# Biased attention of a Perceiver block: bias in sevenths of a head, loaded two heads ahead, and the softmax steps dealt out anew over the engines

## The chip, the cores and the metric

The kernel runs on one core of a Trainium2 chip. The metric is the time of one execution on the device, in microseconds (us): before the change 1890.73 us as the median of 3 runs, from 1882.70 to 1890.92. The core has the engines TensorE (PE; its weight loads are written PEld), VectorE (DVE), ScalarE (ACT), GpSimd (POOL) and SyncE (SP), which here only issues DMAs. SBUF is the memory on the chip with 128 partitions; PSUM has 8 banks of 512 floats per partition, into which PE writes and which POOL cannot reach.

## The reference

A chain of layers works on 128 rows of 256 values (x). The layer that is changed is a cross attention of 16 heads of 16 values over a context of 12544 rows, with a full bias in float32:

```
q = norm(x) @ Wq.T          # 128 rows x 16 heads x 16
k = ctx @ Wk.T              # 12544 rows x 16 heads x 16
v = ctx @ Wv.T
s[h] = q[h] @ k[h].T / 4 + bias[h]       # 128 x 12544 per head
p[h] = softmax(s[h], over the 12544)
out[h] = p[h] @ v[h]                      # 128 x 16
z = norm(x) + concat(out) @ Wo.T
```

The bias is 16 x 128 x 12544 floats, 102.8 MB, and is read once. Before this layer stand the products of the context (keys and values of both cross attentions, stored to scratch in HBM), a grouped cross attention without a bias, a small self attention and a stack of six local layers; behind it a feed forward, a recurrence and a layer of experts. None of these is touched.

## The kernel before

Every layer is a stage: a function that writes one instruction list per engine, with semaphores of its own and a barrier of all engines at its end (`Core.run`). The layer in question runs as three stages out of `cross("biased", ...)`: `queries`, `attention` and `project_out`.

The scores of a head are 128 rows by 12544 columns. `attention` cuts them into 14 units (`ch`) of 896 columns, seven blocks of 128. For every unit these steps follow each other:

- `scores` (PE, line 622): two matmuls of 448 columns into a pair of PSUM banks. Queries and keys are each kept as a high and a low part, so the contraction runs over 96 rows: keys of two heads (32 rows) three times, with the queries of the other head set to zero. One load of keys serves two heads.
- `keep` (DVE, line 742): adds the bias, which lies already in the buffer of scores in SBUF, writes the sum over it and takes the maximum of the unit in one pass. A one-element clear of `gate` goes ahead of it (line 741).
- `head_max` (DVE, line 749), once per head: minus the maximum over the 14 units.
- `exp` (ACT, line 695): exponential of the 896 columns in place in SBUF, with minus the maximum as its bias and the sum as a second result.
- `turn` (PE, line 634): seven transposes into two banks.
- `keep_prob`: the transposed probabilities from PSUM to SBUF, four blocks by ACT (line 714), three by DVE (line 757).
- `weigh` (PE, line 646): seven matmuls with the values, into four lanes of 32 partitions; per head `fold` sums up the lanes and `divide` divides by the sum.

PE's list, in the steady part, is for each unit: scores of the unit 16 further on (a head and `LEAD` = 2 units), turn of this unit, weigh of the unit before. There are two buffers of scores of 128 x 12544 floats, one per parity of the head.

SP's list sets when data comes. The bias of head h+2 is loaded in two halves of 3.2 MB (`load_bias`, line 541), each as soon as the transposes of the same half of head h are done. The values of head h+1 come in two halves (`load_v`, line 537), spread over the two row halves of `v_half` by POOL (line 585). The keys of the next two heads come in two column halves, each as three DMAs of 32 partitions (`load_key_tile`, line 370), behind the last scores that read the old ones.

## Time and profile before

| | us |
|---|---|
| median of 3 runs | 1890.73 |
| the profiled execution | 1887.02 |
| its span, first to last instruction | 1885.3 |
| stages `queries`, `attention` and `project_out` in it | 1144.1 to 1750.3 |

The profile comes from one execution. Its span is 1.7 us shorter than the time of that execution, and that time is 3.7 us below the median. The stages of the change take 606 us, about a third. Engines' busy shares over the whole span are 83% for PE, 58% for DVE, 53% for ACT and 9% for POOL, but they are means over stages of very different kinds, so the rows below are all of named stretches. "Idle before" in a group's row is the time for which that engine stood just before those instructions, with what ended it; "issue" there means that nothing was recorded that ended it. A DMA's time to landing runs from its issue until its semaphore is raised, and so includes the time in which it queued behind others. The DMA share is the mean busy share of the 16 DMA engines; GB/s is what they moved.

### The profile page before, as it was taken

The numbers are of one execution on the slowest core, as the hardware profiler recorded it, in microseconds if no ns is written. First come the engines' busy times: TensorE is split into PE (matmuls) and PEld (weight loads), VectorE is DVE, ScalarE is ACT, GpSimd is POOL, SyncE is SP. The second block draws the span as 40 slices with busy tenths as digits, with TensorE's granted clock in tenths as the row PEclk, the third lists the DMA queues.
The fourth block names the chain that finished last, engine by engine and source line by source line (L and its number), as shares of the span: only waits on it lengthen the run. The fifth ranks groups of instructions, "written<-read, shape, count | busy, mean of one in ns | idle before, by whom it ended". The sixth has DMA issues, their size and how long they took to land. (4 is left out here: it accounts for less than half of the span.)

```text
span 1885.3 us, 38316 instructions
## 1 busy us (share of the span) xinstructions
PE 1558.6 (83%) x13805; PEld 1223.7 (65%) x13805; DVE 1097.2 (58%) x2504; ACT 1007.4 (53%) x2044; POOL 168.1 (9%) x201
## 2 busy tenths in 40 slices
PE   6999659999999993488888883878978878979468
PEld 5998537777777772376666763556656656657367
DVE  3434268888888855366645562756757756755240
ACT  4545238888888880233323332456757756758132
POOL 0000011111111101200000000010101110111010
PEclk9999859999999996588998896688989988989689
DMA  5999830105101001423332306889788879772245
GB/s 174 331 305 317 255 86 27 36 26 111 54 27 34 26 10 35 160 92 112 134 133 67 116 18 145 324 275 270 254 296 264 278 276 299 262 265 87 92 158 203
DMA packets 82295, 303.19 MB, mean 161 GB/s; under 512 B 8284, under 2 KB 49376, under 8 KB 74720
## 3 DMA queue, kind: packets, MB, share of 16 engines
q1 hardware_dynamic: 82208, 302.02, 49.4%
q8 instruction: 55, 0.90, 0.2%
q14 instruction: 32, 0.26, 0.0%
HBM read 253.70 MB, written 48.30 MB: 160 GB/s over the span
## 5 line engine op out<-in xcount | busy, mean ns | idle before, releaser
L742 DVE CUSTOM_DVE_ANT_0 biased_scores<-banks,biased_scores 128x896 f32<-128x896 f32 x224 | 242.9, 1087 | 116.9 <-issue 116.1
L734 DVE TENSOR_SCALAR_CACHE_REDUCE gqa_scores<-banks 128x896 f32<-128x896 f32 x224 | 243.9, 1091 | 83.9 <-PE banks L622 82.8
L634 PE MATMUL banks<-ident,biased_scores 128*128 128x128 f32 x1568 | 227.2, 286 | 75.0 <-DVE biased_probT L757 75.0
L634 PEld LDWEIGHTS banks<-ident,biased_scores 128*128 128x128 f32 x1568 | 197.0, 148 | 100.2 <-DVE biased_probT L757 78.7
L695 ACT ACTIVATE biased_scores<-biased_scores,biased_neg_max 128x896 f32<-128x896 f32 x224 | 234.5, 1047 | 25.3 <-DVE biased_neg_max L749 25.3
L695 ACT ACTIVATE gqa_scores<-gqa_scores,gqa_neg_max 128x896 f32<-128x896 f32 x224 | 234.5, 1047 | 19.3 <-DVE gqa_neg_max L749 19.3
L714 ACT COPY biased_probT<-banks 128x512 f32<-128x512 f32 x224 | 131.8, 588 | 178.0 <-PE banks L634 177.3
L634 PE MATMUL banks<-ident,gqa_scores 128*128 128x128 f32 x1568 | 209.6, 273 | 0.0
L634 PEld LDWEIGHTS banks<-ident,gqa_scores 128*128 128x128 f32 x1568 | 184.9, 141 | 20.1 <-issue 3.2
L622 PE MATMUL banks<-biased_keys,biased_q_head 96*128 96x448 f32 x448 | 164.8, 454 | 30.0 <-POOL biased_q_head L578 21.6
L622 PE MATMUL banks<-gqa_keys,gqa_q_head 96*128 96x448 f32 x448 | 157.2, 436 | 23.0 <-POOL gqa_q_head L578 21.1
L714 ACT COPY gqa_probT<-banks 128x512 f32<-128x512 f32 x224 | 131.8, 589 | 68.8 <-PE banks L634 67.9
L646 PE MATMUL banks<-biased_probT,biased_v_half 128*32 128x128 f32 x3136 | 151.5, 292 | 0.4 <-issue 0.4
L646 PE MATMUL banks<-gqa_probT,gqa_v_half 128*32 128x128 f32 x3136 | 142.7, 280 | 0.0
L757 DVE COPY biased_probT<-banks 128x384 f32<-128x384 f32 x224 | 124.1, 554 | 19.1 <-PE banks L634 18.9
L757 DVE COPY gqa_probT<-banks 128x384 f32<-128x384 f32 x224 | 124.0, 554 | 15.1 <-PE banks L634 14.8
L622 PEld LDWEIGHTS banks<-biased_keys,biased_q_head 96*128 96x128 f32 x448 | 74.3, 208 | 80.3 <-issue 40.6
L294 PE MATMUL banks<-ctx_part,wk_part 128*128 128x448 f32 (+1 forms) x504 | 106.9, 370 | 19.0 <-DVE ctx_part L348 17.3
L622 PEld LDWEIGHTS banks<-gqa_keys,gqa_q_head 96*128 96x128 f32 x448 | 70.6, 198 | 69.7 <-DVE gqa_scores L734 42.9
L646 PEld LDWEIGHTS banks<-biased_probT,biased_v_half 128*32 128x32 f32 x3136 | 87.0, 113 | 42.4 <-issue 41.3
L294 PEld LDWEIGHTS banks<-ctx_part,wk_part 128*128 128x128 f32 (+1 forms) x504 | 86.0, 171 | 36.9 <-issue 18.0
L646 PEld LDWEIGHTS banks<-gqa_probT,gqa_v_half 128*32 128x32 f32 x3136 | 82.6, 109 | 37.4 <-issue 37.2
(312 smaller groups left out, 2027.2 us busy)
## 6 DMA issues: line engine op xcount, KB each, us to landing
biased_scores<-in_bias SPq DMA_DIRECT2D x32, 3136.0 KB, 10.6
biased_keys<-keys_scratch SPq DMA_DIRECT2D x42, 784.0 KB, 13.3
keys_scratch<-keys_out SPq DMA_DIRECT2D x56, 448.0 KB, 7.1
loc_wqkv<-in_loc_Wqkv SPq DMA_DIRECT2D x6, 3072.0 KB, 10.1
moe_w<-in_moe_W SPq DMA_DIRECT2D x16, 1024.0 KB, 6.6
values_scratch<-vals_out SPq DMA_DIRECT2D x7, 2240.0 KB, 11.1
ctx_tile<-in_ctxT SPq DMA_DIRECT2D x14, 896.0 KB, 9.9
gqa_v_raw<-values_scratch SPq DMA_DIRECT2D x32, 392.0 KB, 3.1
```

The source lines that it names most:

```text
L294: mm = pe.matmul(c.bank(u)[0:m, 0:HC], wk_part[:, a, k, w0:w0 + m], ctx_part[par][:, b, k, n * HC:(n + 1) * HC], start=(t == 0), stop=(t = ...
L622: mm = pe.matmul(c.sc[ch % 2][:, k, 0:HC], q_head[par][0:KP, :], keys[0:KP, ch * CH + k * HC:ch * CH + (k + 1) * HC], start=True, stop=True)
L634: mm = pe.transpose(c.single[u][:, (b - b0) * S:(b - b0 + 1) * S], s[par][:, col:col + P], c.ident[:, :])
L646: mm = pe.matmul(c.single[2 + par][VW * lane:VW * (lane + 1), 0:S], v_half[ch // HALF][:, (ch % HALF) * BLK + b, :], probT[ch % 2][:, b, : ...
L695: act.activation(part, part, ACT.Exp, bias=neg_max[par][:, 0:1], accum_out=chunk_sum[par][:, ch:ch + 1]).then_inc(exp_ready, 1)
L714: act.copy(probT[ch % 2][:, b0:b1, :], c.single[0][:, 0:(b1 - b0) * S].rearrange("p (b s) -> p b s", s=S)).then_inc(kept_prob[0], 1)
L734: dve.tensor_scalar(dst, src, 1.0, LOWEST, ALU.mult, ALU.max, accum_out=chunk_max[par][:, ch:ch + 1]).then_inc(kept, 1)
L742: dve.tensor_tensor_reduce(dst, src, dst, 1.0, LOWEST, ALU.add, ALU.max, chunk_max[par][:, ch:ch + 1]).then_inc(kept, 1)
L757: dve.tensor_copy(probT[ch % 2][:, b0:b1, :], c.single[1][:, 0:(b1 - b0) * S].rearrange("p (b s) -> p b s", s=S)).then_inc(kept_prob[1], 1)
```

## The change

The layer gets functions of its own: `sided_queries` and `biased_attention` in place of `queries` and `attention`. What they do otherwise:

- **Keys.** They are kept per head, in two row halves: partitions 0 to 47 hold the three parts of one head for context columns 0 to 6271, partitions 64 to 111 the same for columns 6272 to 12543. A unit's two score matmuls contract over 48 rows each, one on either half. The queries are laid out to match. The keys of a head come in six DMAs of 16 partitions each, two heads ahead.
- **Bias.** It is laid out on the host so that each seventh of a head (two units, one of each half, 128 x 1792 floats) is contiguous. Each is one DMA of 917.5 KB with a semaphore of its own, issued as soon as the transposes of those two units of head h are done.
- **Values.** Those of head h come in one DMA; POOL copies them once per head into a buffer with a column of ones, so that the sum of the probabilities falls out of `weigh`.
- **Softmax.** POOL subtracts the maximum in place (128 x 896), PE transposes the result (`A_LEAD` is 16 units, as before), and ACT takes the exponential on the way from PSUM to SBUF, in two pieces of 512 and 384 columns. ACT's pass over SBUF with its sum and DVE's copy of three blocks are gone.
- **Start.** The loads of the first two heads' keys, bias and values are issued from the stage of the queries, on semaphores that outlast it.
- **Loops.** All 16 heads are written out; before, heads 2 to 13 were a loop.

```diff
+def load_slab(c, sp, bias, h, j):
+    sp.dma_start(c.scores[h % 2][:, j, :, :].rearrange("p s r -> p (s r)"), bias[h, j]).then_inc(c.slab_in[h % 2][j], 16)
+
+def load_sided_keys(c, sp, keys_dram, h):
+    half = c.T // 2
+    for side in range(2):
+        for rep in range(3):
+            sp.dma_start(c.sided_keys[h % 2][SIDE * side + rep * HD:SIDE * side + (rep + 1) * HD, :].bitcast(F32),
+                         keys_dram[rep % SPLIT, h * HD:(h + 1) * HD, side * half:(side + 1) * half]).then_inc(c.keys_in[h % 2], 16)
+
+def load_values(c, sp, v_dram, h):
+    sp.dma_start(c.v_raw[h % 2][:, :, :], v_dram[h]).then_inc(c.v_in[h % 2], 16)
...
+def sided_queries(nc, c, name, w_dram, bias, keys_dram, v_dram):
...
+        @block.sync
+        def _(sp):
+            sp.dma_start(wq[:, :, :, :].rearrange("p k h r -> p k (h r)"), w_dram).then_inc(w_in, 16)
+            load_sided_keys(c, sp, keys_dram, 0)
+            for j in range(SLABS):
+                load_slab(c, sp, bias, 0, j)
+            load_values(c, sp, v_dram, 0)
+            load_sided_keys(c, sp, keys_dram, 1)
+            for j in range(SLABS):
+                load_slab(c, sp, bias, 1, j)
+            load_values(c, sp, v_dram, 1)
+            sp.wait_ge(w_in, 16)
...
+def biased_attention(nc, c, name, bias, keys_dram, v_dram):
...
+        @block.sync
+        def _(sp):
+            for h in range(NH - 2):
+                sp.wait_ge(made, UNITS * (h + 1))
+                load_sided_keys(c, sp, keys_dram, h + 2)
+                for j in range(SLABS):
+                    if j == 2:
+                        sp.wait_ge(v_placed, h + 1)
+                        load_values(c, sp, v_dram, h + 2)
+                    sp.wait_ge(turned[1], UNITS * h + 2 * j + 2)
+                    load_slab(c, sp, bias, h + 2, j)
...
+        @block.gpsimd
...
+            for e in range(ALL):
+                h, n = divmod(e, UNITS)
+                if n == 0:
+                    pool.wait_ge(max_ready, h + 1)
+                pool.tensor_scalar(region(e), region(e), neg_max[h % 2][:, 0:1], None, ALU.add).then_inc(lowered, 1)
+                if n == 4 and h + 1 < NH:
+                    place(h + 1)
...
+        @block.tensor
...
+            for a in range(A_LEAD):
+                scores(a)
+            for e in range(ALL):
+                if e + A_LEAD < ALL:
+                    scores(e + A_LEAD)
+                turn(e)
+                if e > 0:
+                    weigh(e - 1)
...
+                act.activation(probT[e % 2][:, b0:b1, :].rearrange("p b s -> p (b s)"), turn_bank[u][:, 0:(b1 - b0) * S], ACT.Exp).then_inc(prob_kept[u], 1)
...
+                dve.tensor_tensor_reduce(part, pair[a % 2][:, :, 0:HALF_RUN], part, 1.0, LOWEST, ALU.add, ALU.max,
+                                         unit_max[h % 2][:, n:n + 1]).then_inc(kept, 1)
...
-        cross("biased", tiled(a["wqD"]), False, c.v_dram[NKV:], 1, a["bias"], c.k2_dram, tiled(a["woD"]), c.xn, c.z)
+        biased("biased", tiled(a["wqD"]), c.v_dram[NKV:], a["bias"], c.k2_dram, tiled(a["woD"]), c.xn, c.z)
```

The list of SP in the stages of the layer, from the weights of the queries on, before the change (the rows end where the loop begins):

```order
130 L395 DMA biased_wq<-in_wqD 128x2x768
131 L370 DMA biased_keys<-keys_scratch 32x12544 x3
132 L378 UNCONDITIONAL_BRANCH
133 L534 UNCONDITIONAL_BRANCH
134 L541 DMA biased_scores<-in_bias 128x6272 x2
135 L537 DMA biased_v_raw<-values_scratch 128x784
136 L541 DMA biased_scores<-in_bias 128x6272
137 L537 DMA biased_v_raw<-values_scratch 128x784
138 L541 DMA biased_scores<-in_bias 128x6272
139 L370 DMA biased_keys<-keys_scratch 32x6272 x3
```

The same stretch of SP's list after the change:

```order
130 L1921 DMA biased_wq<-in_wqD 128x2x1808
131 L1902 DMA biased_keys<-keys_scratch 16x6272 x6
132 L1895 DMA biased_scores<-in_bias 128x1792 x7
133 L1907 DMA biased_v_raw<-values_scratch 128x1568
134 L1902 DMA biased_keys<-keys_scratch 16x6272 x6
135 L1895 DMA biased_scores<-in_bias 128x1792 x7
136 L1907 DMA biased_v_raw<-values_scratch 128x1568
```

The shape behind a DMA is partitions by floats. A load of keys went to 32 partitions and now goes to 16, and there are as many bytes of keys, bias and values per two heads as before; the loads of two whole heads stand ahead of the first wait of the attention.

POOL's list in the attention after the change, from the clearing of the value buffers (`biased_v`) on; `biased_neg_max` is minus the maximum of the head:

```order
119 L2021 MEMSET biased_v 128x98x16 x2
120 L2024 MEMSET biased_v 128x98 x2
121 L2018 COPY biased_v<-biased_v_raw 128x98x16
122 L2030 TENSOR_SCALAR biased_scores<-biased_scores,biased_neg_max 128x896 x5
123 L2018 COPY biased_v<-biased_v_raw 128x98x16
124 L2030 TENSOR_SCALAR biased_scores<-biased_scores,biased_neg_max 128x896 x14
```

POOL had two passes over half the values per head there and a copy of one head's queries; it now has 14 passes of 896 columns and one copy of 1568, and every transpose of PE waits for one of them.

## Rows read from the trace of the kernel before

**Rows 1.** Windows of 510 and 34 us: start:end, length, busy by engine, PEclk, DMA share, GB/s.
```profile
1203.00:1713.00 510.00, 434.26 (x4733) 330.19 (x4732) 332.31 (x878) 334.05 (x629) 57.84 (x44) 0.89 0.83 270
1339.00:1373.00 34.00, 34.00 (x411) 26.09 (x408) 28.16 (x76) 28.52 (x54) 4.00 (x3) 1.00 0.81 255
```

**Rows 2.** Waits, 1203 to 1710 us: who waited <- for whom: us, times, longest.
```profile
ACT biased_probT L714 <- PE banks L634: 175.2, 196, 10.3
DVE biased_scores L742 <- issue: 113.5, 138, 9.1
PE banks L634 <- DVE biased_probT L757: 75.0, 15, 8.1
```

**Rows 3.** Groups by line, 1203 to 1710 us: busy us, mean ns | idle before.
```profile
L742 DVE CUSTOM_DVE_ANT_0 biased_scores<-banks,biased_scores 128x896 f32<-128x896 f32 x204 | 221.7, 1087 | 114.2 <-issue 113.5
L695 ACT ACTIVATE biased_scores<-biased_scores,biased_neg_max 128x896 f32<-128x896 f32 x203 | 212.0, 1045 | 0.0
...
L714 ACT COPY biased_probT<-banks 128x512 f32<-128x512 f32 x204 | 119.7, 587 | 175.9 <-PE banks L634 175.2
L757 DVE COPY biased_probT<-banks 128x384 f32<-128x384 f32 x203 | 112.4, 554 | 4.7 <-PE banks L634 4.5
```

**Rows 4.** DMA issues of the page: count, KB each, median us to landing.
```profile
biased_scores<-in_bias SPq DMA_DIRECT2D x32, 3136.0 KB, 10.6
biased_keys<-keys_scratch SPq DMA_DIRECT2D x42, 784.0 KB, 13.3
keys_scratch<-keys_out SPq DMA_DIRECT2D x56, 448.0 KB, 7.1
...
keys_scratch<-keys_out SPq DMA_DIRECT2D x28, 224.0 KB, 6.8
...
biased_wq<-in_wqD SPq DMA_DIRECT2D x1, 768.0 KB, 6.1
```

**Rows 5.** Windows in which one kind of DMA runs, columns as in rows 1.
```profile
1198.00:1202.00 4.00, 3.32 (x8) 1.61 (x7) 3.59 (x14) 1.44 (x3) 0.37 (x1) 0.50 1.08 458
1218.00:1222.00 4.00, 4.00 (x49) 3.06 (x48) 3.13 (x8) 3.37 (x7) 0.00 (x0) 1.00 0.95 201
1226.00:1230.00 4.00, 4.00 (x49) 3.12 (x48) 1.73 (x5) 3.36 (x8) 0.00 (x0) 1.00 0.98 412
...
125.00:126.00 1.00, 1.00 (x9) 1.00 (x8) 0.00 (x0) 0.43 (x1) 0.00 (x0) 1.00 1.04 176
...
127.00:128.00 1.00, 1.00 (x8) 0.95 (x7) 0.00 (x0) 0.43 (x1) 0.00 (x0) 1.00 1.01 398
```

**Rows 6.** Timeline, start of the layer and two units: start us, us, engine, line.
```profile
1144.57 1.46 SPq L370 DMA_DIRECT2D biased_keys<-keys_scratch  x3
...
1202.81 1.70 PE L634 MATMUL banks<-ident,biased_scores 128*128 128x128 f32 x7
...
1210.34 0.93 PE L634 MATMUL banks<-ident,biased_scores 128*128 128x128 f32 x7
...
1212.28 0.93 PE L634 MATMUL banks<-ident,biased_scores 128*128 128x128 f32 x7
```

**Rows 7.** POOL's groups over the whole span, by shape.
```profile
L893 POOL TENSOR_SCALAR_AFFINE_SELECT rel_scores<-rel_scores 128x2048 f32<-128x2048 f32 x1 | 2.0, 2006 | 9.3 <-DVE rel_scores L983 9.3
...
L889 POOL TENSOR_TENSOR rel_t<-rel_band,rel_r 128x2048 f32<-128x2048 f32 x1 | 5.7, 5740 | 21.1 <-DVE rel_r L970 21.1
...
L1155 POOL COPY loc_rows<-loc_rows_all 128x384 f32<-128x384 f32 x1 | 0.5, 509 | 0.0
```

**Rows 8.** Timeline, end of the attention and of the layer.
```profile
1739.39 0.96 PE L634 MATMUL banks<-ident,biased_scores 128*128 128x128 f32 x7
...
1740.90 0.95 PE L634 MATMUL banks<-ident,biased_scores 128*128 128x128 f32 x7
...
1743.81 0.23 DVE L767 TENSOR_SCALAR biased_attn<-banks,biased_inv_total 128x16 f32<-128x16 f32 x1 [1.08 <-PE banks L653]
...
1749.86 0.42 DVE L823 TENSOR_TENSOR z_rows<-x_normed,banks 128x256 f32<-128x256 f32 x1 [4.05 <-PE banks L815]
```

More of the change, by code:

```diff
@@ L52, in sem, with lasting @@
         return self.sems[-1]
+    def lasting(self, name):
+        return self.nc.alloc_semaphore(name)
     def run(self, stage, *args):
@@ L109, in _ @@
             pool.wait_ge(filled, 5)
+            pool.memset(c.lane_fold[:, :], 0.0).then_inc(lanes_built, 1)
+            for j in range(4):
+                pool.wait_ge(lanes_built, j + 1)
+                pool.affine_select(out=c.lane_fold[:, :], in_=c.lane_fold[:, :], compare_op=ALU.not_equal, fill=1.0,
+                                   base=-VW * j, pattern=[[-1, VM]], channel_multiplier=1).then_inc(lanes_built, 1)
             for part in range(SPLIT):
@@ L1892, in cross, with biased @@
                 c.run(project_out, name, wo, base, dst)
+        def biased(name, wq, v_dram, bias, keys_dram, wo, base, dst):
+            with ExitStack() as mem:
+                c.qa = mem.enter_context(nc.sbuf_tensor(f"{name}_queries", [P, NH // GRP, GRP * S], F32R))
+                c.attn = mem.enter_context(nc.sbuf_tensor(f"{name}_attn", [S, D], F32))
+                c.scores = [mem.enter_context(nc.sbuf_tensor(f"{name}_scores{i}", [P, SLABS, 2, RUN], F32)) for i in range(2)]
+                c.sided_keys = [mem.enter_context(nc.sbuf_tensor(f"{name}_keys{i}", [P, c.T // 2], F32R)) for i in range(2)]
+                c.v_raw = [mem.enter_context(nc.sbuf_tensor(f"{name}_v_raw{i}", [P, c.T // P, HD], F32)) for i in range(2)]
+                slab_loads(c, name)
+                c.run(sided_queries, name, wq, bias, keys_dram, v_dram)
+                c.run(biased_attention, name, bias, keys_dram, v_dram)
+                c.run(project_out, name, wo, base, dst)
         c.run(consts)
```

190 lines of the change are left out of this document (188 added, 2 removed).

## The prediction, made before the changed kernel was run

> **What bounds the kernel now.** First the windows over the attention: in its 510 steady us PE is busy for 434, DVE and ACT for a third less, POOL for 58, and the 16 DMA engines for 0.83 of the time at 270 GB/s; in the 34 us from 1339 on PE has no gap at all [rows 1]. So two resources take turns. Then the waits [rows 2]: ACT's copies wait 175 us for the transposes, PE waits 75 us for DVE's copy of the probabilities in only 15 pieces (up to 8.1 us each), and DVE stands 114 us ahead of the pass that adds the bias, released by nothing recorded, up to 9.1 us at a time. DVE works in order: a bias that is late holds up the bias pass, the copy queued behind it, and so the transposes. That is the DMA wait, in three disguises.
>
> Then the pace. A unit without a gap takes 1.94 us (transposes at 1210.34 and 1212.28, rows 6), 27.2 us per head of 14. The groups have 204 units in 507 us [rows 3], 2.49 us each and 34.8 per head. So 7.6 us per head are waits for data.
>
> Then what the DMAs cost. The issues [rows 4] give the bytes: per head two halves of bias of 3136 KB (6.42 MB), values of 0.80 MB, and for two heads six loads of keys of 784 KB (4.82 MB). The rates differ by kind [rows 5]: while the bias runs, 412 to 458 GB/s at a share of 1; while keys run, 201 GB/s, also at a share of 1. Per head: bias 6.42 MB / 420 GB/s = 15.3 us, values 1.9 us, keys 2.41 MB / 201 = 12.0 us, together 29.2 us. Over 34.8 us that is a share of 0.84, and the profile has 0.83: the prices fit, and the queue is idle one sixth of the time because the bias comes in halves that are released late.
>
> **Why keys are slow decides the forecast.** It isn't the length of a row: a row of bias and a row of keys are the same 6272 floats, 25 KB, from HBM. It isn't the scratch as such. What differs is that a load of keys goes to 32 partitions and one of bias to 128. The stores of the first stage say the same: 224 KB from 64 partitions land in 6.8 us, 448 KB from 128 in 7.1 [rows 4], and within one burst the rate is 176 GB/s where the 64-partition store runs and 398 where the 128-partition ones do [rows 5]. So a DMA that touches few partitions has all engines busy and moves half. After the change a load of keys goes to 16 partitions.
>
> The Trainium skill (SBUF — State Buffer, "Door 1: The DMA port swizzle") says that bandwidth goes by how many of 16 ports the partitions reach, with 104 GB/s measured for partitions 0 to 15 and 189 for 0 to 31, and that two DMAs in flight don't add up. The trace agrees for 32 and 128; for 16 no row shows it. At 104 GB/s the keys of a head would take 23.2 us, against 24.0 in the sum below.
>
> **The change part by part.**
>
> Keys. Same bytes, 2.41 MB per head. Lower bound: the rate of 32 partitions stays, 12.0 us per head (fully free at 420 GB/s it would be 5.7). Upper: half the partitions, half the rate again, 24.0 us. The nearest row is the one at 201 GB/s, but it is itself the effect, so I take the upper, 24.0.
>
> Bias. 15.3 us per head as before, from 7 KB rows instead of 25 KB; values 1.9. What goes is the idle queue: a seventh is issued after each two units, 11 units ahead of its use, with up to six more in the queue, where a half had some 5 units. Gain at most the idle 34.8 - 29.2 = 5.6 us per head.
>
> Sum of the queue: 24.0 + 15.3 + 1.9 = 41.2 us per head, more than anything else costs:
> - PE loses nothing that I can price (scores over 48 rows: between today's cost and half of it); at most 27.2 us per head.
> - DVE: bias pass 1.09 and its neighbours, about 1.2 per unit, 17 us per head; the 0.55 us copy is gone [rows 3].
> - ACT: two exponentials from PSUM in place of 1.05 + 0.59 us [rows 3]; between the copy's 0.59 for 512 columns and twice that for the pair, at most 17 us per head.
> - POOL: 14 passes and a copy. A one-input pass runs from 0.51 us for 384 columns to 2.01 for 2048, so 0.97 for 896; a two-input one takes 5.74 for 2048, so 2.5 [rows 7]. One input plus a number per partition: I take 0.97, 15 us per head; at 2.5 it would be 39 with the copy. Both are under 41.2.
> All this lies beside the queue, so removing ACT's and DVE's passes earns nothing while the queue is the bound. SP issues 14 DMAs of under 0.5 us per head. POOL's new pass stands between the maximum and the transposes; behind it in POOL's list are only the next passes.
>
> GPSIMD Engine Reference of the Trainium skill, "Engine selection", calls one-input work on that engine roughly line rate and two-input work about twice as slow as VectorE. The rows agree, and the sum is the same either way.
>
> Start. The keys' first DMA was issued at 1144.57 [rows 6]. Ahead of it the weights grow from 768 to 1808 KB: 6.1 us to landing [rows 4] and 2.5 more, so keys begin to flow at about 1151. From there the queue has no gap: 16 x 41.2 = 659, the last bias is in at 1810, plus 1.5 for its completion (an estimate). That the first two heads load earlier is inside this; the first transposes come later than 1202.8 [rows 6], since PE's list has two units of head 1 ahead of them, whose keys are third in the queue: 1151 + 41.2 + 24 = 1216.
>
> Tail. Two bias passes and the maximum 2.5, POOL's first pass 1.0, fourteen units of transposes and weighing at 1.51 each (1739.39 to 1740.90, rows 8) = 21.1, some 3 for PE's clock after a stall (granted 0.89 over the 510 us, 1.00 in the stretch without gaps, rows 1; the 3 is an estimate), the last steps 1.6: 29. The last division ends at 1810 + 1.5 + 29 = 1841. Now it is 1744.0 [rows 8], so +97. The layer's end (the addition at 1749.86) moves with it.
>
> Constants: five small POOL instructions more, +1 us. Code written out for all heads instead of a loop: the first two heads already were, and run at 1.94 us per unit; nothing.
>
> The profiled execution took 1887.0 us; 1887 + 97 + 1 = 1985. It is 3.7 us under the median of the runs shown, which is within their spread.
>
> **Rivals.**
> 1. The engines drift apart. The six key loads of a head go to different 16-partition groups. If an engine that is a bit early can write to the next group while others finish, groups overlap and the keys cost between 12 and 24, say 18 us: 35.2 per head, 1151 + 563 + 31 = 1745, so +1 and 1889 (1865 to 1930). For it: six different groups follow each other. Against it: the 32-partition loads, three in a row to three groups, stay at 201 with no sign of overlap.
> 2. The rate does not fall further with 16 partitions (the other side: faster). 29.2 per head, PE almost as long: 1151 + 467 + 31 = 1649, -95, so 1793. Decided at the keys' rate: the layer is faster than now as long as 16 heads fit in 1744 - 31 - 1151 = 562 us, 35.1 per head, keys of 17.9 us, 135 GB/s. For it: 64 and 32 partitions cost nearly the same, so partitions alone don't tell. Against: that halving from 128 to 64 did cost a factor of 2.
> 3. As 2, but POOL's pass costs 2.5 us: 39 us per head from about 1190, 1190 + 624 + 4 = 1818, +74, 1961; at 2.1 us still 33 per head and about 1870. For it: it has a second operand; against: that operand is one number per partition.
> 4. The change doesn't take effect as told, for instance because the bias is still late for another reason: 1887.
>
> **Chances.** Forecast 0.55 (its own range 1965 to 2010), rival 1 0.20, rival 2 0.14, rival 3 0.06, others 0.05. A measurement of this kernel tells about 0.5% (9 us) from no change. Faster: 0.14 + a third of rival 1 + a little of 3 = 0.22. Same: 0.08. Slower: 0.70. The range 1880 to 2010 holds the forecast and most of rivals 1 and 3 and leaves out rival 2.
>
> **What would show it.** Right: windows in which keys run have about 100 GB/s at a DMA share near 1, 24 us in a row per head; the mean DMA share in the attention is over 0.95 at about 235 GB/s; PE waits once per head, for POOL or for the keys, and its clock falls there; heads follow each other at 41 us; first transposes at about 1216; POOL's pass at 1.0 us. Wrong: keys at 200 GB/s, heads every 29 us; or POOL's list without gaps; or key packets of very different lengths, which is rival 1.

## The result, and the profile after

| | before | after |
|---|---|---|
| median, us | 1887.99 (4 executions, 1882.70 to 1890.92) | 1971.99 (1948.18, 1959.59, 1984.38, 2004.47) |
| profiled execution, us | 1887.02 | 1948.18 |
| its span, us | 1885.3 | 1946.5 |
| last addition of the layer, us | 1749.86 | 1809.91 |

The changed kernel is slower: ratio 1.035, 95% interval 1.028 to 1.042. That ratio leaves out the two executions that ran at a lower clock, 1984.38 and 2004.47, and so lies below the ratio of the medians, 1.044; the ratios below are taken in the same way, and where two runs are compared, the comparison goes by them. The forecast was 1985. The time also scatters by 3% now, where it scattered by 0.4% before. The trace is of the fastest of the four executions; what follows from it explains 1948, and the way from there to 1972 and 2004 has to be argued from the experiments.

The page of the changed kernel, groups of instructions over the whole span (busy us, mean ns | idle before) and DMA issues. They answer to [rows 3], [rows 4] and [rows 7]:

```profile
L2030 POOL TENSOR_SCALAR biased_scores<-biased_scores,biased_neg_max 128x896 f32<-128x896 f32 x224 | 560.5, 2527 | 14.5 <-DVE biased_neg_max L2130 14.5
L2104 ACT ACTIVATE biased_probT<-banks 128x512 f32<-128x512 f32 x448 | 220.8, 541 | 390.0 <-PE banks L2054 389.5
L2054 PE MATMUL banks<-ident,biased_scores 128*128 128x128 f32 x1568 | 233.7, 292 | 131.4 <-POOL biased_scores L2030 131.3
L2124 DVE CUSTOM_DVE_ANT_1 biased_scores<-banks,biased_scores 128x896 f32<-128x896 f32 x224 | 242.9, 1089 | 131.2 <-issue 127.5
...
biased_scores<-in_bias SPq DMA_DIRECT2D x112, 896.0 KB, 18.9
biased_keys<-keys_scratch SPq DMA_DIRECT2D x96, 392.0 KB, 17.9
```

The first row holds the surprise: POOL's pass takes 2.53 us, not 0.97, and POOL stood idle ahead of it for 14.5 us in all, before the very first pass. From then on its list goes on without a gap, but for one wait shown below. ACT, which now takes the exponentials from PSUM, waits 390 us for the transposes, and the transposes wait for POOL.

Windows of the changed kernel, with the columns of [rows 1] and [rows 5] (busy PE, PEld, DVE, ACT, POOL, PEclk, DMA share, GB/s): the whole attention, the stretch that rows 1 show of before, then three of 4 us, and two of 20 us in which the keys of one head run.

```profile
1206.00:1800.00 594.00, 455.05 (x5119) 307.00 (x5119) 241.16 (x676) 222.80 (x461) 581.14 (x239) 0.94 0.89 240
...
1203.00:1713.00 510.00, 389.23 (x4353) 261.01 (x4353) 221.96 (x621) 187.83 (x390) 494.14 (x204) 0.95 1.00 266
...
1420.00:1424.00 4.00, 3.31 (x44) 2.42 (x44) 1.95 (x5) 1.65 (x4) 4.00 (x3) 1.00 0.79 104
1456.00:1460.00 4.00, 4.00 (x34) 2.85 (x32) 1.66 (x5) 1.01 (x2) 4.00 (x3) 0.73 0.72 137
1428.00:1432.00 4.00, 3.45 (x45) 2.24 (x43) 1.36 (x5) 1.96 (x4) 4.00 (x2) 1.00 0.99 406
...
1150.50:1170.50 20.00, 8.71 (x64) 8.54 (x64) 5.52 (x8) 2.39 (x4) 0.00 (x0) 0.76 0.93 122
1370.50:1390.50 20.00, 15.05 (x182) 9.97 (x179) 8.13 (x23) 7.78 (x16) 20.00 (x9) 1.00 0.93 119
```

Two things are full at once. POOL is busy for 581 of 594 us. And in the 510 us from 1203 the DMA engines are busy all the time (share 1.00, before 0.83) while moving 266 GB/s, less than the 270 of before [rows 1]. While keys run, a window of 4 us has 104 GB/s in one head and 137 in another. But a packet of keys is 3 us long here and is counted where it begins, so 4 us are too short to read a price from: these windows have DMA shares of only 0.79 and 0.72. Over 20 us the keys of the first head ran at 122 GB/s and those of another at 119, at a share of 0.93. A head's 2.41 MB at 120 are 20 us. While bias runs the rate is 406, as before [rows 5].

Timeline of the changed kernel (start us, us, engine, line): the moment at which each head's maximum is ready, for three heads on end; the first transposes; the last division; the end of the layer.

```profile
1287.50 0.17 DVE L2130 TENSOR_REDUCE biased_neg_max<-biased_unit_max 128x1 f32<-128x14 f32 x1
...
1323.94 0.17 DVE L2130 TENSOR_REDUCE biased_neg_max<-biased_unit_max 128x1 f32<-128x14 f32 x1
...
1360.38 0.17 DVE L2130 TENSOR_REDUCE biased_neg_max<-biased_unit_max 128x1 f32<-128x14 f32 x1
...
1211.66 1.75 PE L2054 MATMUL banks<-ident,biased_scores 128*128 128x128 f32 x7
...
1803.74 0.23 DVE L2139 TENSOR_SCALAR biased_attn<-banks,biased_inv 128x16 f32<-128x16 f32 x1
...
1809.91 0.42 DVE L833 TENSOR_TENSOR z_rows<-x_normed,banks 128x256 f32<-128x256 f32 x1 [4.02 <-PE banks L825]
```

From the second head to the eleventh, heads follow each other every 36.44 us, and that to a hundredth; the last five distances lie between 36.2 and 36.7, and the first one is 45.1, since POOL waits in it (below). In e1 below, where the data set the pace, the distances wander by up to 16 us; POOL, which works off its list here, is even. POOL's list per head is 14 passes and a copy of 1.49 us: 36.44 leaves 2.50 per pass. The last division comes 59.9 us later than before (1803.74 against 1743.81 in [rows 8]), and that sum can be read from the same timelines: the first maximum is ready at 1206.0 instead of 1200.4, 5.6 us; the fifteen distances from there to the last maximum (1761.2, before 1718.0) average 37.0 instead of 34.5, 37.6 us; and behind the last maximum stand 42.5 us instead of 25.8, 16.7 us, since POOL's fourteen passes of the last head come only then.

Waits of the changed kernel, 1206 to 1760 us:

```profile
PE banks L2054 <- POOL biased_scores L2030: 118.8, 171, 13.0
...
POOL biased_v L2018 <- DMA biased_v_raw<-values_scratch: 12.6, 1, 12.6
...
PE banks L2044 <- DMA biased_keys<-keys_scratch: 7.3, 3, 3.5
```

PE's large wait is for POOL, 171 times, in a stretch in which POOL makes some 210 passes. For keys it waited three times. In this execution PE waits for keys for 7.3 us in all. POOL itself waited once, 12.6 us for the values of head 1, which stand last in the queue that the stage of the queries issues, behind both heads' keys and bias; behind that copy in its list are the passes.

### The profile page after: what moved, and what is told of

Same layout as the page of the kernel before. It is cut to its first block and busy times, and to the rows that moved or that the text cites. A ratio compares the mean times of both kernels' runs of the same rounds, so it can differ in the third digit from the quotient of the medians.

```text
span 1946.5 us, 36895 instructions
## 1 busy us (share of the span) xinstructions
PE 1548.9 (80%) x13837; PEld 1181.7 (61%) x13837; DVE 985.8 (51%) x2246; ACT 865.1 (44%) x1808; POOL 689.3 (35%) x395
## 5 line engine op out<-in xcount | busy, mean ns | idle before, releaser
L2030 POOL TENSOR_SCALAR biased_scores<-biased_scores,biased_neg_max 128x896 f32<-128x896 f32 x224 | 560.5, 2527 | 14.5 <-DVE biased_neg_max L2130 14.5
L2104 ACT ACTIVATE biased_probT<-banks 128x512 f32<-128x512 f32 x448 | 220.8, 541 | 390.0 <-PE banks L2054 389.5
L2054 PE MATMUL banks<-ident,biased_scores 128*128 128x128 f32 x1568 | 233.7, 292 | 131.4 <-POOL biased_scores L2030 131.3
L2054 PEld LDWEIGHTS banks<-ident,biased_scores 128*128 128x128 f32 x1568 | 178.0, 147 | 194.9 <-POOL biased_scores L2030 188.6
L744 DVE TENSOR_SCALAR_CACHE_REDUCE gqa_scores<-banks 128x896 f32<-128x896 f32 x224 | 243.9, 1091 | 84.6 <-PE banks L632 83.5
L595 POOL TENSOR_TENSOR gqa_v_half<-gqa_v_raw,ones 128x784 f32<-128x784 f32 x32 | 60.0, 1875 | 357.1 <-PE banks L656 325.7
L2068 PE MATMUL banks<-biased_probT,biased_v 128*32 128x128 f32 x3136 | 148.5, 288 | 0.0
L2044 PE MATMUL banks<-biased_keys,biased_queries 48*128 48x448 f32 x448 | 112.6, 500 | 44.0 <-POOL biased_v L2024 30.4
L2122 DVE MEMSET biased_gate<- 128x1 f32 x224 | 13.2, 59 | 211.7 <-issue 166.5
L2068 PEld LDWEIGHTS banks<-biased_probT,biased_v 128*32 128x32 f32 x3136 | 85.6, 112 | 40.5 <-issue 39.8
```

Of the source, the lines that this page charges most:

```text
L744: dve.tensor_scalar(dst, src, 1.0, LOWEST, ALU.mult, ALU.max, accum_out=chunk_max[par][:, ch:ch + 1]).then_inc(kept, 1)
L2030: pool.tensor_scalar(region(e), region(e), neg_max[h % 2][:, 0:1], None, ALU.add).then_inc(lowered, 1)
L2054: mm = pe.transpose(turn_bank[u][:, (b - b0) * S:(b - b0 + 1) * S], region(e)[:, b * P:(b + 1) * P], c.ident[:, :])
L2068: mm = pe.matmul(acc[h % 2][VW * lane:VW * (lane + 1), 0:S], v[h % 2][:, (n % 2) * (NB // 2) + (n // 2) * BLK + b, :], probT[e % 2][:, b, ...
L2104: act.activation(probT[e % 2][:, b0:b1, :].rearrange("p b s -> p (b s)"), turn_bank[u][:, 0:(b1 - b0) * S], ACT.Exp).then_inc(prob_kept[u], 1)
```

## The experiments

The theory behind the first four, A: POOL's pass (36.4 us per head) and the queue of loads lie so close together that taking away either alone gains little, and the scatter is the queue's. Rivals: the queue alone is the bound, or POOL alone.

**e1_pool_half**: POOL's pass halved, keys as they are. The maximum is subtracted from 448 of a unit's 896 columns and left in the others.

```diff
-pool.tensor_scalar(region(e), region(e), neg_max[h % 2][:, 0:1], None, ALU.add)
+pool.tensor_scalar(region(e)[:, 0:HALF_RUN], region(e)[:, 0:HALF_RUN], neg_max[h % 2][:, 0:1], None, ALU.add)
```

> GpSimd subtracts the maximum from 448 of each unit's 896 columns, the rest is left as it is; all else as in the changed kernel. The pass should fall from 2.53 to about 1.3 us, so GpSimd from 36.5 to about 20 us per head. Theory A (GpSimd's pass and the queue of loads are both near 37 us per head): the queue remains, keys at 3.2 us per row of 16 partitions or somewhat less give 20 + 17.5 = 37 us per head, time 1930 to 1985 and as scattered as before. Theory B (GpSimd alone is the bound, the queue has room): the layer falls to TensorE's pace of about 27 us per head, time about 1800.

Measured: 1929.80 us (1924.81 to 1971.71), ratio 1.022 (1.019 to 1.025). Its group and a window of its attention:

```profile
L2030 POOL TENSOR_SCALAR biased_scores<-biased_scores,biased_neg_max 128x448 f32<-128x448 f32 x224 | 310.3, 1406 | 134.1 <-DVE biased_neg_max L2130 134.1
...
1203.00:1713.00 510.00, 407.40 (x4439) 278.45 (x4440) 225.01 (x635) 193.25 (x397) 292.06 (x210) 0.86 0.99 267
```

POOL is now busy for 292 of 510 us, and still the kernel is only 25 us faster than the changed one by the ratios (1.022 against 1.035), 23 by the traced executions. The DMA engines are at 0.99, and PE now waits for keys for 84.6 us, in 14 times. The distance of heads, which was 36.4, now wanders between 26.7 and 42.5 us. Its mean over the fifteen distances is 36.4 us, which is what POOL's list needed: the queue by itself has the same pace. Most of what was gained is the end, where POOL's passes of the last head take half as long: behind the last maximum stand 25.9 us instead of 42.5.

**e2_keys_quarter**: the whole pass of POOL, but from head 2 on the keys only for a quarter of the columns; in the others stand the keys of heads 0 and 1.

```diff
+            n = half if h < 2 else half // 4
-            ...[..., :].bitcast(F32), keys_dram[..., side * half:(side + 1) * half])
+            ...[..., 0:n].bitcast(F32), keys_dram[..., side * half:side * half + n])
```

> From head 2 on only the first quarter of the columns of each key row is loaded (the rest keep the keys of heads 0 and 1); GpSimd's pass is whole. The queue needs 5 + 17.5 us per head. Theory A: GpSimd's 36.5 us per head stays, time 1940 to 1950 in every run, so the scatter of the changed kernel (1948 to 2004) goes with the keys. Theory C (the queue is the bound, as forecast): the layer falls well below, to under 1900.

Measured: 1946.83 us (1943.85 to 1950.27), ratio 1.031 (1.029 to 1.034). A window:

```profile
1206.00:1760.00 554.00, 432.38 (x4793) 288.44 (x4793) 246.72 (x692) 207.02 (x428) 541.87 (x223) 0.95 0.66 212
```

The queue has a third of its time free (0.66), and the time is that of the changed kernel's fastest execution, because POOL's 36.5 us per head stand: POOL alone sets a floor near 1947, and that is already slower than the kernel before. What does go is the scatter: 0.3% instead of 3%. That what lies above the floor, up to 2004, goes with the keys is suggested by these four executions and not shown, since none of the slower ones has a trace.

**e3_both**: both edits.

> Both edits: half of GpSimd's pass and a quarter of the keys from head 2 on. Theory A: what is left is TensorE at 1.94 us per unit or a little less, 27 us per head, time about 1790 to 1800. If something else of the change holds the layer (the order of the queue, the wait for a head's maximum), it stays over 1850.

Measured: 1791.10 us (1790.19 to 1795.47), ratio 0.949 (0.947 to 0.952). A window, and two heads' maxima in the timeline:

```profile
1237.00:1664.00 427.00, 412.02 (x5031) 286.63 (x5029) 234.33 (x659) 218.37 (x454) 317.82 (x230) 0.98 0.78 257
...
1273.71 0.17 DVE L2131 TENSOR_REDUCE biased_neg_max<-biased_unit_max 128x1 f32<-128x14 f32 x1
1300.40 0.17 DVE L2131 TENSOR_REDUCE biased_neg_max<-biased_unit_max 128x1 f32<-128x14 f32 x1
```

PE is busy for 412 of 427 us, and heads come every 26.7 us. By the ratios, of the time of the kernel before, e1 took 1.3% off the changed kernel (25 us) and e2 0.4% (8 us); both together took 8.6% (162 us). That is what two bounds of the same height look like: 36.4 us per head for POOL's list and 36.4 for the queue, and 26.7 once both are gone. It settles theory A.

**e4_immediate**: is it the operand, a number per partition, that makes POOL's pass slow? A constant in its place:

```diff
-pool.tensor_scalar(region(e), region(e), neg_max[h % 2][:, 0:1], None, ALU.add)
+pool.tensor_scalar(region(e), region(e), -8.0, None, ALU.add)
```

> GpSimd adds a constant (-8) instead of the head's maximum, over all 896 columns; same waits. If the number per partition as second operand makes the pass 2.53 us, it falls to about 1.0 us and the time to that of the run with half a pass; if the operation itself costs it, the pass stays at 2.5 us and the time at about 1948 or somewhat more.

Measured: 1953.52 us (1952.46, 1954.58), ratio 1.035 (1.033 to 1.037).

```profile
L2030 POOL TENSOR_SCALAR biased_scores<-biased_scores 128x896 f32<-128x896 f32 x224 | 548.7, 2450 | 32.2 <-DVE biased_neg_max L2130 14.5
```

2.45 against 2.53 us. The operand costs 0.08 us; the arithmetic itself costs 2.7 ns per column, where a copy of 1568 columns takes 1.49 us, 0.95 ns per column.

**e7_off_pool**: can the pass simply go elsewhere? ACT takes the even units, DVE the odd ones, nothing is left out.

```diff
-                pool.tensor_scalar(region(e), region(e), neg_max[h % 2][:, 0:1], None, ALU.add).then_inc(lowered, 1)
+                act.activation(region(e), region(e), ACT.Identity, bias=neg_max[h % 2][:, 0:1]).then_inc(lowered[0], 1)
...
+                dve.tensor_scalar(region(e), region(e), neg_max[h % 2][:, 0:1], None, ALU.add).then_inc(lowered[1], 1)
```

> The whole subtraction, but on ScalarE for the even units (Identity with the maximum as bias, two units ahead) and on VectorE for the odd ones, none on GpSimd. ScalarE then has about 1.5 us per unit, VectorE about 1.7. GpSimd theory: with its 36.5 us per head gone, only the queue is left, so it comes out like e1, 1925 to 1970. If GpSimd's pass had been the only bound it would be about 1800.

Measured: 1975.75 us (1966.62 to 2006.67), ratio 1.048 (1.042 to 1.054). Groups from 1203 to 1713 us, and a wait from 1203 to 1760 us:

```profile
L2108 ACT ACTIVATE biased_scores<-biased_scores,biased_neg_max 128x896 f32<-128x896 f32 x91 | 94.1, 1034 | 45.5 <-DVE biased_neg_max L2138 45.5
L2153 DVE TENSOR_SCALAR biased_scores<-biased_scores,biased_neg_max 128x896 f32<-128x896 f32 x91 | 71.3, 783 | 0.0
...
PE banks L2042 <- DMA biased_keys<-keys_scratch: 85.3, 14, 10.1
```

The same pass takes DVE 0.78 and ACT 1.03 us, less than a third and two fifths of POOL's time, and both had room. Yet the kernel is no faster than the changed one, and 2.6% slower than e1 by the ratios, where I had expected e1's time. With POOL gone as a bound, PE waits 85 us for keys, and the distance of heads runs from 31 to 45 us. e1 has that same wait, though, 84.6 us; the 49 us between them must come from the two new passes or from what they shift, and no run takes that apart. So a queue with whole keys keeps the layer slower than before without POOL (e1 and e7 alike), and it is the keys that have to be mended first.

**e5_keys_act_queue**: e1 with the keys issued from ScalarE's queue, so that they don't stand in one line with the bias.

```diff
-                load_sided_keys(c, sp, keys_dram, h + 2)
+                if e % UNITS == 0 and e // UNITS < NH - 2:
+                    act.wait_ge(made, UNITS * (e // UNITS + 1))
+                    load_sided_keys(c, act, keys_dram, e // UNITS + 2)
```

> As the run with half of GpSimd's pass (e1), but from head 2 on ScalarE issues the loads of keys, on its own queue, at the start of each head. Leaves the same half of the columns without the subtraction. The queue theory says e1 is held by the time that the engines stand in key rows one behind the other (3.3 us a row when all 16 are in step, 1.7 to 2.4 when they have drifted). If a second queue lets an engine move bias rows while others are in keys, rows fall toward 1.7 to 2 us and the time to 1800 to 1870; if the order of the queues doesn't matter, it stays at 1925 to 1970.

Measured: 1996.00 us (1989.94 to 2012.39), ratio 1.062 (1.056 to 1.068), 66 us slower than e1 by the medians, 4.0% by the ratios. A window, and a wait from 1203 to 1760 us:

```profile
1203.00:1713.00 510.00, 366.62 (x3864) 250.32 (x3865) 195.94 (x558) 169.64 (x346) 251.29 (x182) 0.83 1.00 235
...
PE banks L2042 <- DVE biased_unit_max L2125: 115.7, 20, 16.5
```

The engines are as full as in e1 but move 235 GB/s instead of 267. The bias comes late: PE waits for the bias pass, up to 16.5 us. I had hoped for the opposite. The edit does two more things: ScalarE spends 2.7 to 3.8 us per head on issuing, for which PE waited 12.8 us in all, and the keys stand elsewhere in the order. So it shows that keys on this second queue didn't pay here and lowered what was moved, and not which of these did it.

**e6_keys_32**: e1 with the high and the low part of a side in one DMA to 32 partitions, the third copy to 16.

```diff
+        sp.dma_start(c.sided_keys[h % 2][SIDE * side:SIDE * side + 2 * HD, :].bitcast(F32),
+                     keys_dram[:, h * HD:(h + 1) * HD, cols].rearrange("r d t -> d r t")).then_inc(c.keys_in[h % 2], 16)
+        sp.dma_start(c.sided_keys[h % 2][SIDE * side + 2 * HD:SIDE * side + 3 * HD, :].bitcast(F32),
+                     keys_dram[0, h * HD:(h + 1) * HD, cols]).then_inc(c.keys_in[h % 2], 16)
```

> As e1 (half of GpSimd's pass), but the high and the low part of a head's keys come interleaved in one DMA of 32 partitions per side, the third copy still in one of 16. Same bytes, same matmuls. If the partitions of a load set its rate: 2 x 2 rows at 1.97 us and 2 rows at 3.25 us, 14.4 + 17.5 = 32 us per head, time about 1835. If the price is per byte of keys whatever the partitions, it stays at 1925 or above.

Measured: 1933.65 us (1894.41, 1932.96, 1934.35, 1955.65) against 1883.82 of before. A wait, and one of its instances in the timeline:

```profile
PE banks L2046 <- DMA biased_keys<-keys_scratch: 91.5, 13, 9.7
...
1350.04 0.74 PE L2046 MATMUL banks<-biased_keys,biased_queries 48*128 48x448 f32 x2 [8.80 <-DMA biased_keys<-keys_scratch]
```

A miss: no execution comes near 1835. Whether the edit helps at all can't be read from this run, whose four executions lie 61 us apart, the fastest 30 us under e1's fastest and the traced one above all but one of e1's; e8 below tells more. In the records of single packets the first two heads' keys took 14.7 us each, as forecast. Later heads took 20 to 30: 90 of a head's 96 rows were through within 14 to 20 us and the last six, as many as one of 16 engines carries, up to 14 us later. The load has landed only with them, and PE waits about 7 us for keys once per head. The same is to be seen in e1, where from the thirteenth head on 90 rows took 21 to 23 us and all 96 took 30 to 32, and in the last heads of the changed kernel (20 to 21 and 25 to 30). Why the last rows fall behind stays open.

**e8_off_pool_keys_32**: e7 and e6 together, nothing left out.

> Both repairs together, nothing left out: the subtraction as in e7, the keys as in e6. Queue 32 us per head, TensorE 27, so about 1835, which would beat both kernels. Over 1880 if the two new passes hold TensorE up.

Measured: 1930.18 us (1916.65 to 1961.94), ratio 1.024 (1.017 to 1.031). By the ratios 2.4% (45 us) faster than e7, so the wider key loads do help there; 95 us slower than I had expected. PE waits for keys 70 us in 14 times, with the same lag as in e6.

After that I turned round: parts of the change, one at a time, on the kernel before.

**f1_sevenths_alone**: the kernel before, with a head's bias in seven DMAs instead of two.

```diff
-                sp.dma_start(s[par][:, j * HB:(j + 1) * HB], one(bias, h)[:, :, j * HB:(j + 1) * HB]...)
+                sp.dma_start(s[par][:, j * 2 * CH:(j + 1) * 2 * CH], one(bias, h)[:, :, j * 2 * CH:(j + 1) * 2 * CH]...)
...
-                            sp.wait_ge(turned[1], h * NC + HALF * (j + 1))
-                            load_bias(h + 2, par, j)
+                            for p in ((0, 1, 2), (3, 4, 5, 6))[j]:
+                                sp.wait_ge(turned[1], h * NC + 2 * (p + 1))
+                                load_bias(h + 2, par, p)
```

> The kernel before with one part of the change alone: a head's bias is loaded in seven DMAs of 128 x 1792 floats (two units each) in place of two of 128 x 6272, each with its own semaphore and issued as soon as the transposes of its two units of two heads earlier are done. Key loads of 32 partitions, loops, ACT's and DVE's passes as before. Theory A (the part of the change that pays is the finer release, which removes the idle sixth of the queue): the queue needs 29.2 us per head and PE 27.2, so heads follow each other at 29 to 31 us in place of 34.8 from head 2 on: 14 x 4 to 5.6 = 56 to 78 us less, 1810 to 1835. Rival B (the 7.6 us per head are not idle queue but slow key phases, in which nothing else can flow): the total stays within 10 us of 1887. Rival C (rows of 7 KB cost more per byte than rows of 25 KB, or seven separate waits and issues on SP delay the loads): slower, above 1900.

Measured: 1848.69 us (1846.69 to 1849.06), ratio 0.980 (0.978 to 0.983). Faster by 2%, but by 36 us and not 56 to 78. Maxima of three heads in the timeline of the kernel before:

```profile
1345.46 0.17 DVE L749 TENSOR_REDUCE biased_neg_max<-biased_chunk_max 128x1 f32<-128x14 f32 x1
1372.80 0.17 DVE L749 TENSOR_REDUCE biased_neg_max<-biased_chunk_max 128x1 f32<-128x14 f32 x1
1414.55 0.17 DVE L749 TENSOR_REDUCE biased_neg_max<-biased_chunk_max 128x1 f32<-128x14 f32 x1
```

and in that of f1, with three windows of it:

```profile
1329.62 0.17 DVE L750 TENSOR_REDUCE biased_neg_max<-biased_chunk_max 128x1 f32<-128x14 f32 x1
1356.97 0.17 DVE L750 TENSOR_REDUCE biased_neg_max<-biased_chunk_max 128x1 f32<-128x14 f32 x1
1394.65 0.17 DVE L750 TENSOR_REDUCE biased_neg_max<-biased_chunk_max 128x1 f32<-128x14 f32 x1
...
1405.00:1407.00 2.00, 2.00 (x25) 1.56 (x24) 1.81 (x7) 1.68 (x4) 0.98 (x2) 1.00 0.00 0
1409.00:1417.00 8.00, 8.00 (x95) 6.19 (x94) 6.26 (x17) 6.73 (x14) 0.00 (x0) 1.00 0.97 204
1443.00:1447.00 4.00, 2.39 (x19) 1.59 (x20) 3.11 (x8) 0.66 (x2) 0.00 (x0) 0.52 1.02 421
```

Here the mean of 34.8 us per head, on which the prediction had built, falls apart into two kinds of heads: 27.3 us, PE without a gap, and 41.8 in these lines (40.8 to 46.0 over the layer), waiting for data. With sevenths the second kind takes 37.7, from the sixth distance on. Two heads need 2 x 29.2 = 58.4 us of the queue and take 65.0. Most of the rest is seen in the first window: the queue stands still (0 GB/s), and SP's wait for the last scores that read the old keys ends at 1407.5. Keys have one buffer for two heads, so no finer bias can fill that gap. Then the keys take 204 GB/s, and by 1443 PE waits while the bias runs at 421.

**f2_keys_16_alone**: the kernel before, with each key DMA of 32 partitions split in two of 16.

```diff
+        for g in range(2):
+            part = bass.ds(t * KR + g * HD, HD)
+            sp.dma_start(c.keys[rep * KR + g * HD:rep * KR + (g + 1) * HD, cols].bitcast(F32), keys_dram[rep % SPLIT, part, cols]).then_inc(signal, 16)
```

> The kernel before with another part of the change alone: every key DMA of 32 partitions of the biased layer is split into two of 16 partitions, same bytes, same order, on SP's queue. Bias in halves, nothing else changed. Theory A (a DMA to 16 partitions runs at 100 to 140 GB/s where one to 32 runs at 201): keys cost 17 to 24 us per head in place of 12, and if all of it adds to 34.8 us per head, heads come every 40 to 47 us: 14 x 5 to 12 = +70 to +170 us, 1955 to 2055; if the idle sixth of the queue (5.6 us per head) takes it up, 0 to 6 us per head, 1887 to 1975. A row of keys then takes about 3.2 us in step. Rival B (the split costs nothing because neighbouring DMAs to different partitions overlap, as two halves of the same 32): within 10 us of 1887, and windows of keys stay at 200 GB/s.

Measured: 2015.89 us (2012.64 to 2021.38), ratio 1.069 (1.066 to 1.071). A window of 20 us in which keys run, one in which bias runs, and maxima of three heads:

```profile
1350.00:1370.00 20.00, 13.88 (x134) 10.23 (x134) 11.52 (x31) 8.32 (x16) 1.87 (x1) 0.74 0.98 127
1388.00:1392.00 4.00, 4.00 (x47) 3.11 (x48) 3.01 (x8) 2.68 (x6) 0.00 (x0) 1.00 1.03 439
...
1395.55 0.17 DVE L755 TENSOR_REDUCE biased_neg_max<-biased_chunk_max 128x1 f32<-128x14 f32 x1
1422.90 0.17 DVE L755 TENSOR_REDUCE biased_neg_max<-biased_chunk_max 128x1 f32<-128x14 f32 x1
1480.76 0.17 DVE L755 TENSOR_REDUCE biased_neg_max<-biased_chunk_max 128x1 f32<-128x14 f32 x1
```

This one edit, without a byte more, costs 132 us. Keys run at 127 GB/s with all engines busy, and every second head takes 57.9 us instead of 41.8. Per two heads that is 16 us more; 4.82 MB at 127 GB/s are 38 us, at 201 they are 24, difference 14. Nothing of it is hidden, and it scatters by only 0.4%. The order of the six groups of partitions is another one here than in the changed kernel, so its 127 needn't be the rate there.

**f3_sevenths_unrolled**: f1 with all heads written out instead of looped.

```diff
+            if bias is not None:
+                for a in range(PAIRS - 1):
+                    body(a)
+                peeled = peeled[:1]
```

> As f1_sevenths_alone (bias in seven DMAs per head), with all 16 heads written out in the instruction lists in place of a loop over head pairs. Theory A (the instruction fetches of the written-out code, some 2.5 packets of 16 KB per head of about 1.2 us each, fall on one DMA engine, which then lags behind the others, and a load lands only with its last engine): slower than f1_sevenths_alone by 2 to 5 us per head, 30 to 70 us, with more scatter between runs. Rival B (the fetches don't matter): within 10 us of f1_sevenths_alone, and as little scatter.

Measured: 1865.89 us (1861.49 to 1868.95), ratio 0.990 (0.988 to 0.993): 17 us slower than f1, between what the two theories gave. Its scatter is 0.4%, so written-out code isn't what makes the changed kernel scatter. In the profiled executions the layer ends 7 us later than in f1 (1720.5 against 1713.2), and the end of the kernel is 13 us later (span 1859.8 against 1847.0); I can't say what holds up the stages behind. The prediction's "nothing" for the written-out heads was wrong here, by about 7 us in the layer; in the changed kernel it wasn't measured alone.

**g1_keys_copied**: f1, and of the keys only the two different parts come by DMA. The third group of rows, the high part once more, is copied on the chip by POOL, which has little to do there. Nothing is left out.

```diff
+                for rep in range(2):
+                    sp.dma_start(keys[rep * KR:(rep + 1) * KR, cols].bitcast(F32), keys_dram[rep, rows, cols]).then_inc((keys_high, keys_in)[rep][j], 16)
...
+                                for u in range(HALF):
+                                    cols = slice(j * HB + u * CH, j * HB + (u + 1) * CH)
+                                    pool.tensor_copy(keys[2 * KR:3 * KR, cols], keys[0:KR, cols].bitcast(F32)).then_inc(keys_copied[j], 1)
```

> f1_sevenths_alone (the kernel before with the bias in seven DMAs per head), and from the second key tile on only the high and the low part of the keys come by DMA; the third row group, the high part again, is copied on the chip from partitions 0 to 31 to 64 to 95 by POOL, in 14 pieces of 896 columns per two heads. Nothing is left out. Theory A (the queue is the bound, and keys cost their full 2.0 us per row and engine in it): a third of the 24 us of keys per two heads goes, 8 us; f1_sevenths_alone's heads came alternately every 27.4 us (PE without a gap) and 37.5 us (waiting for data), so now 27.4 and 29.5 to 32: 7 times 5.5 to 8 = 38 to 56 us less than its 1848.7, 1793 to 1811. Rival B (what PE lacks in the 37.5 us is the keys' latency and not the queue's throughput; POOL's copy, 0.8 to 1.3 us a piece behind the first DMA, is ready no earlier than the third DMA was): 1840 to 1860. Rival C (POOL's copies hold up the values behind them or DVE beside them): above 1860.

Measured: 1796.11 us (1794.81 to 1798.24), ratio 0.952 (0.950 to 0.954). Faster than the kernel before by 4.8%, where the changed one is slower by 3.5%. Its copies from 1203 to 1660 us, maxima of three heads, and windows:

```profile
L627 POOL CAST biased_keys<-biased_keys 32x896 fp32r<-32x896 f32 x98 | 86.8, 928 | 0.6
...
1374.45 0.17 DVE L774 TENSOR_REDUCE biased_neg_max<-biased_chunk_max 128x1 f32<-128x14 f32 x1
1401.80 0.17 DVE L774 TENSOR_REDUCE biased_neg_max<-biased_chunk_max 128x1 f32<-128x14 f32 x1
1431.32 0.17 DVE L774 TENSOR_REDUCE biased_neg_max<-biased_chunk_max 128x1 f32<-128x14 f32 x1
...
1203.00:1643.00 440.00, 422.52 (x4980) 324.20 (x4978) 339.47 (x896) 350.35 (x662) 148.72 (x155) 0.99 0.86 290
1385.00:1387.00 2.00, 2.00 (x25) 1.56 (x24) 1.85 (x6) 1.68 (x4) 1.01 (x2) 1.00 0.00 0
1387.00:1395.00 8.00, 8.00 (x97) 6.23 (x96) 6.45 (x19) 6.69 (x14) 1.14 (x3) 1.00 0.96 201
```

From the sixth distance on heads come every 27.35 and 29.5 us: the 8 us of keys per two heads that no longer pass through the queue come off the waiting head (37.7 to 29.5) one for one. PE is busy for 422 of 440 us, and its clock is 0.99 where it was 0.89, now that its stalls are nearly gone. The keys' rate is still 201 GB/s; they have only become fewer.

## Why the prediction was right, and where it was not

The forecast of 1985 lies 13 us above the measured median of 1971.99, and slower was right. The reason it gave was right in half. Keys in 16 partitions do cost more than the change saves: with POOL's pass halved or moved away the kernel is still slower than before (e1, e7), and on the kernel before they alone cost 132 us (f2). But in the traced execution the queue isn't what PE waits for; that is POOL's pass, which the prediction had put beside the queue, and which is enough by itself (e2, 1947 us with a quarter of the keys). Two terms of the sum were wrong, in opposite senses: it had 41.2 us per head for the queue and 15 for POOL, and both came out near 36.4. That the number is near is partly luck.

- **POOL's pass: the step that failed.** The prediction had bounds of 0.97 and 2.5 us and took the lower one; measured are 2.53. The rows behind the lower end were of a select and a copy [rows 7], 1.0 and 1.3 ns per column. An addition on the same engine, even with a constant (e4), takes 2.7 ns per column, the price of the two-input row. Operations of one engine and one number of inputs don't cost the same. The upper end would have been right, and "both are under 41.2" held only as long as the queue was at 41.2. Its 39 us per head "with the copy" don't follow from its own rows either: 14 x 2.5 and a copy of 1.6 are 36.6, which is what was measured.
- **The rule cited with it.** GPSIMD Engine Reference of the Trainium skill, "Engine selection", calls one-input work roughly line rate. The copy agrees with it (0.95 ns per column), the addition with one tensor doesn't: 2.53 us on POOL against 0.78 on DVE (e7).
- **Keys: 24.0 us per head were too many.** Half the partitions again did not mean half the rate again: the first head's keys went at 122 GB/s, 20 us, and no head's packets took longer than 3.2 us in the mean, 19 us for the six of each engine. Over the attention a packet of keys took 2.76 us, 16.5 us per head. That is rival 1, "between 12 and 24", with a chance of 0.20. The bias, on the other hand, took 17.6 us per head instead of 15.3 (7 KB packets of 0.316 us in the mean, 0.275 in the median), so some of the cost of the keys shows up there. With 2.0 for the values the queue comes to about 36 us per head, as much as POOL.
- **The rate cited with it.** SBUF — State Buffer of the Trainium skill, "Door 1: The DMA port swizzle", has 104 GB/s for partitions 0 to 15. The rates here, for loads to six such groups one after the other, lie above it: 119 to 122 over 20 us in the changed kernel, 127 in f2.
- **The sum.** 36.4 instead of 41.2 us per head would be 1985 - 16 x 4.8 = 1908 by the prediction's own account; the traced execution has 1948. The other 40 us lie in where the heads are counted from: the queue's sixteen heads begin at 1151 and are followed by a tail of 29, POOL's begin at 1206 and have next to none, 55 - 29 = 26 us; and POOL's wait for the values of head 1 adds 12.6. With POOL as the bound the account of rival 3 is the fitting one: 1206 + 224 x 2.50 + 15 x 1.49 + 12.6 = 1801, and the last transposes begin at 1800.6. Rival 3 had a chance of 0.06; its 1961 was within 13 us of the profiled execution, by luck as well: with 36.6 for its 39 it would have been 1190 + 16 x 36.6 + 4 = 1780 for the layer and 1924, and POOL's later start (1206 for 1190) and its 12.6 us of waiting, neither of which it had, make up for that.
- **The executions above 1948.** They have no trace. That they come from the keys is suggested by e2, which scatters little with a quarter of them. The slowest, 2004, is 3.5 us per head above the traced one, 39.9. Keys at 122 GB/s take 19.7 us; with the traced execution's bias and values that is a queue of 39.3. So a run in which the keys of every head are as slow as those of the first would nearly give it. This is argued and not shown.
- **First transposes** at 1211.7, forecast 1216. The rest of the program +1.2 (the span grew by 61.2, the end of the layer moved by 60.0), forecast +1 for the constants; which instructions the 1.2 belong to wasn't looked into. The 1.5 us for the completion of the last load and the 3 us for PE's clock in the forecast's tail are shown by no run: the traced execution ends with POOL's passes, one every 2.50 us.
- **The rows that were to decide.** "About 100 GB/s at a share near 1": 119 to 122 at 0.93. "Mean share over 0.95": 1.00, at 266 GB/s and not 235. "Heads every 41 us": 36.4. "PE waits once per head": it waits in most units, for POOL. "POOL's list without gaps" had been named as what would show it wrong, and that is what the trace has.
- **What bounded the kernel before.** The idle queue was valued at 5.6 us per head at most; f1 got 2.0 (the mean distance fell from 34.5 to 32.5), and most of the rest is the wait of the keys for their buffer.

## What to carry to other kernels

Where two resources are within a few per cent, relieve each alone and then both: here 25 and 8 us, and then 162. Price an operation on GpSimd by a row of the same operation, not of the same number of inputs. And before a load is rearranged, see what its destination does to the rate; the way that paid was to send fewer bytes over the slow road and have an idle engine make the copy.

## What the runs showed of the hardware that I had not expected

- GpSimd's addition of one number to 896 float32 columns takes 2.53 us (2.45 with a constant, 1.41 for 448), a copy of 1568 columns 1.49, a copy of 896 columns from partitions 0 to 31 to 64 to 95 takes 0.93.
- The same keys, the same bytes: 201 to 204 GB/s in DMAs to 32 partitions (f1, g1, rows 5), 127 in DMAs to 16 (f2), with the engines busy 0.95 to 0.98 of the time.
- The changed kernel scatters by 3% from execution to execution, e1, e6, e7 and e8 by 2 to 3%; with a quarter of the bytes of keys (e2) it is 0.3%. The kernel before with keys to 16 partitions (f2) has 0.4%, so these loads alone don't make the scatter.
- In loads of 96 rows of keys, the last six can land 10 us behind the other 90 (e1, e6, the last heads of the changed kernel); in f1 it is under 1 us for most loads.
- With the slow loads on a second queue all of them together moved less, 235 GB/s for 267, both at a DMA share of 0.99 to 1.00 (e5, e1).
- Heads written out instead of looped cost 17 us of 1849 on the kernel before with sevenths (f3, f1).
